# The softmax's exponentials kept in PSUM, and read there by the normalise

### What does this kernel compute?

```python
scores = jnp.einsum('bhqd,bhkd->bhqk', qs, ks) * SCALE
attn = jax.nn.softmax(scores, axis=-1)
out = jnp.einsum('bhqk,bhkd->bhqd', attn, v)
out = out.transpose(0, 2, 1, 3).reshape(b, t, H * VD)
return out @ wo
```

### Which lines change?

The exponential writes its result over the scores in S[t] instead of into probs, and the normalise reads S[t] and writes probs. The wait for the earlier turn moves with the write of probs, from the exponential to the normalise, and the scores of the next head wait for the normalise instead of the exponential.

```diff
             def scores(n, t):
...
                 if n:
-                    pe.wait_ge(s["exp_done"], QT * (n - 1) + t + 1)
+                    pe.wait_ge(s["probs_done"], QT * (n - 1) + t + 1)
...
             def softmax(n, t):
                 act.wait_ge(s["max_done"], QT * n + t + 1)
-                if n:
-                    act.wait_ge(s["turned"], QT * (n - 1) + t + 1)
-                act.activation(probs[:, t, :], S[t][:, :], ACT.Exp, bias=neg_max[:, n % 2, t:t + 1], scale=1.0,
+                act.activation(S[t][:, :], S[t][:, :], ACT.Exp, bias=neg_max[:, n % 2, t:t + 1], scale=1.0,
                                accum_out=total[:, n % 2, t:t + 1]).then_inc(s["exp_done"], 1)
...
                 dve.wait_ge(s["inv_done"], QT * n + t + 1)
-                dve.tensor_scalar(probs[:, t, :], probs[:, t, :], inv[:, n % 2, t:t + 1], None, ALU.mult)\
+                if n:
+                    dve.wait_ge(s["turned"], QT * (n - 1) + t + 1)
+                dve.tensor_scalar(probs[:, t, :], S[t][:, :], inv[:, n % 2, t:t + 1], None, ALU.mult)\
                    .then_inc(s["probs_done"], 1)
```

### What does the profiler show before the change?

The page is one execution under the profiler, slowest core; times in us unless marked ns, Lnnn a source line. Parts: engine busy times, 40 slices in busy tenths (PEclk is TensorE's granted clock), DMA queues, the critical chain, the costliest instruction groups (busy, mean ns, idle before and its releaser), DMA issues. The chain is left out here.

```text
span 307.7 us, 4345 instructions; the slowest of 8 cores (297.8 to 307.7 us)
## 1 busy us (share of the span) xinstructions
PE 277.0 (90%) x1477; PEld 226.1 (73%) x1477; DVE 224.8 (73%) x412; ACT 160.2 (52%) x331; POOL 144.8 (47%) x101
## 2 busy tenths in 40 slices
PE   5696977999899999999989699999889988999992
PEld 5694556876686878888968577654668967998882
DVE  0669779756747798999997744473662899999945
ACT  1358694853753939575857652432564451440332
POOL 1223359357156292948391756432240625764430
PEclk9687685788888888888888899955999999999999
DMA  6980043204406430302000314800004167824101
GB/s 139 261 283 14 32 130 112 100 6 127 152 9 152 123 104 0 93 12 78 25 2 0 100 38 153 265 2 1 0 0 120 56 194 206 272 72 136 69 2 68
DMA packets 15154, 28.55 MB, mean 93 GB/s; under 512 B 2614, under 2 KB 5366, under 8 KB 15132
## 3 DMA queue, kind: packets, MB, share of 16 engines
q1 hardware_dynamic: 15132, 28.27, 31.4%
HBM read 26.82 MB, written 0.52 MB: 89 GB/s over the span
## 5 line engine op out<-in xcount | busy, mean ns | idle before, releaser
L856 DVE TENSOR_SCALAR probs<-probs,inv 128x512 f32<-128x512 f32 x32 | 34.7, 1086 | 1.1
L1007 POOL TENSOR_TENSOR wvo_lo<-wvo_raw,wvo_hi 128x1280 fp32r<-128x1280 f32 x8 | 23.3, 2912 | 20.2 <-ACT wvo_hi L632 20.2
L1512 POOL TENSOR_TENSOR gu_lo<-gu_raw,gu_hi 128x1536 fp32r<-128x1536 f32 (+1 forms) x8 | 26.5, 3309 | 9.2 <-ACT gu_hi L1502 6.9
L1627 PE MATMUL GU<-xT_hi,gu_hi 128*128 128x256 f32 x112 | 28.5, 287 | 2.3 <-issue 1.8
L645 ACT ACTIVATE probs<-X,neg_max 128x512 f32<-128x512 f32 x32 | 22.0, 688 | 12.7 <-DVE neg_max L849 12.3
L1627 PE MATMUL GU<-xT_hi,gu_lo 128*128 128x256 f32 x112 | 28.0, 283 | 0.0
L399 PE MATMUL TR<-ident,probs 128*128 128x128 f32 x128 | 23.2, 313 | 4.9 <-DVE probs L856 4.8
L233 POOL TENSOR_TENSOR q_lo<-q_rot,q_hi 128x512 fp32r<-128x512 f32 x8 | 10.2, 1276 | 36.3 <-ACT q_hi L614 36.3
L861 DVE TENSOR_TENSOR pT_lo<-TR,pT_hi 128x512 fp32r<-128x512 f32 x32 | 21.8, 684 | 7.4 <-ACT pT_hi L652 7.4
L1627 PEld LDWEIGHTS GU<-xT_hi,gu_hi 128*128 128x128 f32 x112 | 21.4, 191 | 4.1 <-issue 3.1
L399 PEld LDWEIGHTS TR<-ident,probs 128*128 128x128 f32 x128 | 17.7, 158 | 8.7 <-DVE probs L856 5.8
(11 more groups left out here) (370 smaller groups left out, 850.5 us busy)
## 6 DMA issues: line engine op xcount, KB each, us to landing
gu_raw<-in_wgu_dram SPq DMA_DIRECT2D x6, 1024.0 KB, 8.4
wvo_raw<-in_wvo_dram SPq DMA_DIRECT2D x8, 640.0 KB, 5.2
dn_raw<-in_wdn_dram SPq DMA_DIRECT2D x6, 512.0 KB, 5.8
wqk_raw<-in_wqk_dram SPq DMA_DIRECT2D x8, 320.0 KB, 7.7
stage<-in_xwkv_dram SPq DMA_DIRECT2D x2, 1024.0 KB, 7.5
stage<-in_x_dram SPq DMA_DIRECT2D x2, 512.0 KB, 8.7
stage<-in_xwq_dram SPq DMA_DIRECT2D x1, 1024.0 KB, 7.5
stage<-in_xwo_dram SPq DMA_DIRECT2D x1, 1024.0 KB, 7.0
```

Source lines behind the costliest of these rows:

```text
L856: dve.tensor_scalar(probs[:, t, :], probs[:, t, :], inv[:, n % 2, t:t + 1], None, ALU.mult)\
L1007: pool.tensor_tensor(wvo_lo[:, j % 2, :], wvo_raw[:, j % 2, :], f32(wvo_hi[:, j % 2, :]), ALU.subtract)\
L1512: pool.tensor_tensor(gu_lo[:, k % 2, 0:POOL_D, 0:width(k)], gu_raw[:, k % 2, 0:POOL_D, 0:width(k)], f32(gu_hi[:, k % 2, 0:POOL_D, 0:width( ...
L1627: mm = pe.matmul(GU[k % 2 * HT + a][:, u * NQ:(u + 1) * NQ], lhsT, rhs, start=i == 0, stop=i == len(steps) - 1)
```

### How long did it take before?

| what | before |
| --- | --- |
| time, median of 3 runs | 303.56 us (302.17 to 305.23) |
| span of the profiled execution, its slowest core | 307.7 us |
| spans of its 8 cores | 297.8 to 307.7 us |
| granted TensorE clock, core 3 (slowest) and core 0 | 0.858 and 0.954 |
| TensorE matmul busy, whole span | 277.0 us, 90% |
| VectorE busy, whole span | 224.8 us, 73% |
| ScalarE busy, whole span | 160.2 us, 52% |
| GpSimd busy, whole span | 144.8 us, 47% |
| TensorE busy, 50 to 170 us, by 20 us | 19.03, 18.98, 20.00, 19.55, 19.86, 17.81 |
| VectorE busy, the same stretches | 15.09, 11.17, 16.03, 18.61, 19.16, 16.38 |

### What did the forecast say?

The prediction took TensorE as the busiest engine in attention (115.2 us of work from 50 to 170 us), hiding most of VectorE's saving. Named idle of 3.7 and 0.4 us gave 303.6 - 4.1 = 299.5 us, range 295 to 303.5.

### Faster or slower?

The kernel now needs 3.0% less time.

The changed kernel takes 294.15 us (median of 4 runs, 293.11 to 295.09), the kernel before 303.37 us (302.17 to 305.23) beside it: a ratio of 0.9703, 95% interval 0.965 to 0.9755. It is faster by about 9.2 us.

A forecast was written before the change was run, and what follows sets the result against it.

The forecast's parts named there:

- the hold: Normalise in attention: its SBUF-to-SBUF form is held while GpSimd works, 2.39 us against 0.49 us undisturbed; long ones shrink to about 0.68 us.
- VectorE loses 12.9 us of work: 32 normalises in attention, reading PSUM instead of SBUF, fall from a mean of 1.086 us to 0.684 us each.
- Most of that is hidden behind TensorE: Attention stage: TensorE keeps its own work and hides most of VectorE's 12.9 us; the end gains 4.1 us.
- the 3.7 and 0.4 us of named idle: TensorE's idle from 50 to 170 us: 3.7 us before the turn in two waits, 0.4 us for late low halves.
- Nothing new on the path: Next head's scores already follow the turn, which waits for the normalise, so their new wait is met when they reach it.
- The way to the other side: Long normalises stay hidden, 32 each pay 0.19 us more before the turn, about 6 us: 309 us worst, nearer 305 half covered.

### Why the prediction fell short

The forecast was 299.5 us, a gain of 4.1 us; the gain is 9.2 us, outside the range given. Direction and the hold were right; the step that priced the hold was not, and the size was less than half of what came. The stage below is the time from the first turn of the probabilities to the last, in the profiled executions, on core 0 unless another is named.

- **The normalise was held while GpSimd worked: right, and the main cause of the gain.** On core 0 of the kernel before 32 normalises took 485 ns at least and 3192 ns at most; after, 750 to 753 ns. With the exponentials left in SBUF and only the form of the normalise changed, to one with its second input in PSUM, which took 0.75 us beside GpSimd's passes too, the kernel took 295.54 us, ratio 0.9728 against the change's 0.9703. With GpSimd's long passes cut to a few columns and nothing else changed it took 295.91 us. The Trainium skill, "SBUF — State Buffer", section "Who interferes with whom", has VectorE's second pair of SBUF ports shared with GpSimd as an exclusive lock, which a `tensor_scalar` can take; the trace agrees, with 2.39 us for a pass that takes 0.49 us alone, ended 0.29 us after GpSimd's. The Trainium skill, "VectorE: DVE Perf Modes", section "Why PSUM operands drop a tier", says that an operand in PSUM rules the two-port mode out; the trace agrees, with 750 to 753 ns in all 32 cases.
- **VectorE loses 12.9 us of work: near.** The new normalise was sized at 684 ns, by passes with other operations, and measured 751 ns. VectorE's busy time in the stage fell by 10.4 us: fourteen longer normalises (0.84 to 3.19 us) lost 16.9 us, sixteen short ones gained 4.2 us, and its other work in that window grew by about 2 us.
- **Most of that is hidden behind TensorE, and the end gains only the 3.7 and 0.4 us of named idle: the step that failed.** The stage went from 124.3 to 114.3 us, so 10.0 us came through. Sums over 50 to 170 us, in which TensorE was the busiest engine, hid that its parts have different limits. From the first turn of head 2 to that of head 7 TensorE worked for 44.3 of 44.5 us; there VectorE's work was hidden, and the part took 44.8 us after the change although two normalises of 2.40 us were gone. From head 7 on VectorE was busy for 57.9 of 62.5 us; this part fell to 55.9 us. On core 3, whose TensorE was granted 0.81 of its clock, it had taken 62.8 us, hardly longer: TensorE did not set its length. Up to head 2 the stage fell from 17.2 to 13.6 us; the holds at head 1, 3.19 and 1.57 us, lay ahead of the 55 us from which the waits were counted.
- **The waits were read where they are small.** They were those of core 3, the core with the longest span, where TensorE's slower work stood in the place of waiting: from head 7 on it was busy for 58.5 us and waited 4.1 us for VectorE, on core 0 it was busy for 53.7 us and waited 8.8 us. VectorE works its list in order, so a held normalise also delays the low halves behind it: all waits of TensorE for VectorE in the stage on core 0 were 12.3 us before and 5.7 us after, and only 6.5 and 0.9 us of them were for the normalise.
- **How much TensorE hides depends on where the work lies and on how it is dealt out.** With 11.7 us of VectorE work put back into the changed kernel evenly, 0.36 us at each normalise, the stage grew by 4.9 us. Put back as seven passes of 1.76 us it grew by 7.7 us, and 2.3 and 1.2 us at head 1 alone cost 2.4 us. Between heads 2 and 7 neither the even passes nor two of the seven long ones cost anything; from head 7 on 7.3 us of even work cost 4.0 us, and 9.2 us in five long passes at least 6.6 us. With GpSimd's passes cut under both kernels, the part from head 7 on took 53.5 us with normalises of 0.49 us and 54.3 us with 0.75 us, so the dearer form costs a little there.
- **Nothing new on the path: right.** No wait of the scores for the normalise shows up. The exponential was expected to keep its 688 ns and took 661 ns.
- **The way to the other side, short normalises growing from 0.49 us, did not come about**, though they grew by 0.26 us and not 0.19 us: the long ones weighed more. Its sum had a slip, as half of 6 us on top of 303.6 us is 306.6 us and not 305.

TensorE's clock had a small part in the gain. From 48 to 55 us core 0 of the kernel before was granted 0.52 of it (1.2 GHz for most of the stretch), after 7 us in which it had worked for 4.7; the changed kernel, after 7 us with the same 4.7, was granted all of it. With VectorE's delay at head 1 alone put back, the first turn of head 2 came 16.6 us after that of head 0 on the seven cores that kept their clock and 17.1 us on the one that did not; the changed kernel had 13.6 us and the kernel before 17.2 us. So an estimated 0.5 us of the 10.0 belong to the clock, by this one core. What brings the lower clock stays open: it also came on two cores of the kernel with the exponentials left in SBUF, where no normalise was held.

### What carries over to other kernels?

When one operation shows a median of 0.49 us and a maximum of 3.19 us, find what runs on the other engines during the long ones before pricing it by its mean; a form that is slower alone and the same every time can be worth more. Before work on a second engine is called hidden, divide the stage into parts and see which engine is busy in each: the same VectorE work was free where TensorE worked for 44.3 of 44.5 us, and mostly paid where VectorE itself was busy for 57.9 of 62.5 us. Price a hold on an in-order engine by all waits behind it, not only by those that name it, and on a core at full clock, since a core with a slowed TensorE shows fewer of them (4.1 us here against 8.8 us). Equal amounts of work do not cost the same: seven long pieces cost 7.7 us, many short ones 4.9 us.

### What did the runs show of the hardware?

A VectorE operation that reads SBUF is not held for that alone: a scalar_tensor_tensor with one input in SBUF, one in PSUM and an SBUF target took 746 to 751 ns in all 32 cases, also in those that began inside a GpSimd pass. And ScalarE's exponential was slightly shorter into PSUM, 661 ns against 688 ns into SBUF.
